# The second feed-forward product of the first layer as three fp32r products of high and low parts

**Profiler page.** One profiled execution on the slowest core, in us unless ns is written; L12 is line 12 of the kernel. 1 busy time (PEld: TensorE's weight loads), 2 busy tenths in 40 slices (PEclk: granted clock), 3 DMA queues, 4 the chain that ended last, 5 costly groups with the idle time before them and its releaser, 6 DMA issues.

```text
span 420.3 us, 7004 instructions; the slowest of 8 cores (413.8 to 420.3 us)
## 1 busy us (share of the span) xinstructions
PE 393.0 (93%) x2424; PEld 304.7 (73%) x2424; DVE 299.1 (71%) x893; ACT 219.5 (52%) x543; POOL 170.8 (41%) x188
## 2 busy tenths in 40 slices
PE   8899999898789999999999899999999998998896
PEld 3866875676458877776888677768886775787794
DVE  3314977979998689758949878698589767834543
ACT  1144413443898246469962644798347376833320
POOL 1000558765103999403505768033159600000490
PEclk9579999999789999999999999999999998999999
DMA  6854311000100030000042000006000000000011
GB/s 174 294 121 100 122 63 50 1 2 5 48 0 8 15 130 29 0 1 2 2 142 64 5 2 0 0 2 170 18 9 2 1 0 2 2 12 9 6 51 50
DMA packets 22195, 17.96 MB, mean 43 GB/s; under 512 B 9932, under 2 KB 20112, under 8 KB 22160
## 3 DMA queue, kind: packets, MB, share of 16 engines
q1 hardware_dynamic: 22160, 17.52, 13.9%
HBM read 14.37 MB, written 2.10 MB: 39 GB/s over the span
## 4 chain that ended last, share of the span: by engine, by line
PE 56%; DVE 20%; POOL 6%; DMA 5%; ACT 5%; issue 4%; SPq 1%; DVEq 0%; POOLq 0%; ACTq 0%
PE bank L976 10%; PE bank L998 9%; PE bank L868 5%; PE bank L852 5%; PE bank L884 4%; PE bank L935 4%; PE bank L805 4%; DMA half_shift<-f 4%; DVE share_b L1442 2%; PE bank L717 2%; POOL rn L1724 2%; DVE share_b L1421 2%; DVE ss L1404 2%; ACT share_a L1119 2%; DVE share_b L1419 2%
## 5 line engine op out<-in xcount | busy, mean ns | idle before, releaser
L805 PE MATMUL bank<-wqkv_sb,hTq 128*128 128x512 f32 x288 | 72.8, 401 | 1.5 <-DVE share_b L1421 1.0
L976 PE MATMUL bank<-hTf,w_sb 128*128 128x512 f32 (+1 forms) x330 | 66.7, 353 | 3.4 <-DVE hTf L1395 1.5
L1119 ACT ACTIVATE share_a<-share_a,lowest 128x256 f32<-128x256 f32 (+1 forms) x128 | 60.4, 476 | 11.6 <-DVE lowest L1454 11.4
L805 PEld LDWEIGHTS bank<-wqkv_sb,hTq 128*128 128x128 f32 x288 | 52.7, 188 | 15.7 <-DVE share_b L1421 3.1
L976 PEld LDWEIGHTS bank<-hTf,w_sb 128*128 128x128 f32 x330 | 52.5, 189 | 14.3 <-DVE hTf L1395 3.1
L1454 DVE CUSTOM_DVE_ANT_0 share_a<-bank,mask 128x256 f32<-128x256 f32 (+1 forms) x128 | 44.2, 384 | 12.9 <-PE bank L852 12.4
L1724 POOL TENSOR_TENSOR rn<-ss,minus_half 128x16 f32<-128x16 f32 x16 | 46.9, 2930 | 1.3
L1467 DVE TENSOR_SCALAR share_a<-share_a,rs 128x256 f32<-128x256 f32 (+1 forms) x128 | 42.0, 370 | 2.3
L868 PE MATMUL bank<-ident,share_a 128*128 128x128 f32 x224 | 37.2, 289 | 5.6 <-ACT share_b L1129 3.3
L868 PEld LDWEIGHTS bank<-ident,share_a 128*128 128x128 f32 x224 | 25.4, 144 | 19.1 <-issue 11.2
L1609 POOL TENSOR_TENSOR rstd<-mv,eps_t 128x2 f32<-128x2 f32 (+1 forms) x12 | 2.4, 196 | 90.4 <-DVEq L1552 67.3
(11 more groups left out here) (180 smaller groups left out, 753.0 us busy)
## 6 DMA issues: line engine op xcount, KB each, us to landing
w_st<-in_L_ffn_wqkv_dram SPq DMA_DIRECT2D x2, 1536.0 KB, 11.1
w_st<-in_L_ffn_w_dram SPq DMA_DIRECT2D x4, 640.0 KB, 4.0
w_sb<-in_L_ffn_w_dram SPq DMA_DIRECT2D x2, 640.0 KB
x<-in_L_attn_x_dram SPq DMA_DIRECT2D x2, 512.0 KB, 7.3
share_a<-in_L_wmod_dram SPq DMA_DIRECT2D x1, 1024.0 KB, 13.3
x_spill<-x SPq DMA_DIRECT2D x2, 512.0 KB, 3.1
attn_wT<-in_L_ffn_wo_dram SPq DMA_DIRECT2D x2, 512.0 KB, 4.8
w_st<-x_spill SPq DMA_DIRECT2D x2, 512.0 KB, 5.3
```

What stands on the lines that cost most here:

```text
L805: last = pe.matmul(ps[j][:], hTq[:, a, c, tile(t)], wqkv_sb[:, b, c, j * INNER:(j + 1) * INNER], start=(n == 0), stop=(n == len(TERMS) - 1))
L976: last = pe.matmul(w1_bank(o, k)[:, 0:width], w1_sb[:, b, q, at:at + P], hTf[:, a, q, tokens], start=(n == 0), stop=(n == len(TERMS) - 1))
L1119: act.activation(keys, keys, ACT.Exp, bias=lowest[:, k:k + 1], scale=-1.0, accum_out=sums[:, k:k + 1]).then_inc(exp_ready, 1)
```

**Starting point.**

| | value |
|---|---|
| time, median of 3 runs | 420.89 us (419.23 to 422.96) |
| the profiled execution's own time | 422.1 us |
| its span on the slowest core | 420.3 us |
| spans of the eight cores | 413.8 to 420.3 us |
| busy: TensorE, weight load, VectorE | 93%, 73%, 71% |
| busy: ScalarE, GpSimd | 52%, 41% |
| chain that ended last: TensorE, VectorE | 56%, 20% |
| chain, line 998 (the product with `w2`) | 9% |

**Reference program.**

```python
def _layer(x, wqkv, qs, ksc, wo, lg, lb, w1, b1, w2, b2):
    ...
    x = x + o @ wo
    h = shift_token(x)
    mu = h.mean(-1, keepdims=True)
    var = h.var(-1, keepdims=True)
    h = (h - mu) / jnp.sqrt(var + 1e-05) * lg + lb
    h = h @ w1 + b1
    a, g = jnp.split(h, 2, axis=-1)
    h = a * jax.nn.gelu(g, approximate=False)
    x = x + h @ w2 + b2
    return x
for l in range(DEPTH):
    x = _layer(x, wqkv[l], q_scale[l], k_scale[l], wo[l], ln_g[l], ln_b[l], w1[l], b1[l], w2[l], b2[l])
```

**Change tried.** In passes 0 and 1 the product with `w2` becomes high x high, high x low and low x high, all fp32r. ScalarE rounds each chunk of `u` to its high part, VectorE subtracts to get the low part, and `f_w2` waits for the low parts. The last chunk holds both parts of its 42 rows in one operand (rows 0 to 41 and 64 to 105), with `w2` laid out likewise, so it takes two products; a tile has 17. GpSimd splits the weights of the first layer before the rotation tables, and their load is issued earlier, right after the first `wqkv`. Passes 2 and 3 keep the fp32 product. The gated chunks of passes 0 and 1 move to the area of `oT_parts`, so the high parts written there by the next pass wait for `w2_filled`.

```diff
@@ -77,9 +81,12 @@
         wqkv_sb = sb("wqkv_sb", [P, 2, C, 3 * INNER], F32R)
         w1_sb = sb("w1_sb", [P, 2, C, W1COLS], F32R)
         wo_sb = sb("wo_sb", [P, PAIRS, D], F32R)
-        w2_sb = sb("w2_sb", [P, UC, D])
-
-        attn_wT_at = nc.sbuf_base
+        w2_at = base()
+        w2_raw = sb("w2_raw", [P, UC, D])
+        w2_low = over("w2_low", [P, UC, D], w2_at, F32R)
+        w2_sb = sb("w2_sb", [P, UC, D], F32R)
+
+        attn_wT_at = base()
         attn_wT = sb("attn_wT", [P, 3, C, D])
         wo_low = over("wo_low", [P, PAIRS, D], attn_wT_at, F32R)
         w_st = sb("w_st", [P, C * 3 * INNER])
@@ -106,19 +113,27 @@
         mod_bc = [sb(f"mod_bc{l}", [P, 4, D]) for l in range(LANES)]
 
 
+        hn_at = base()
         hn = sb("hn", [P, T, D])
+        hn_chunks = hn[:, :, :].rearrange("p (c t) d -> p c (t d)", c=2)
+        u_high_hn = over("u_high_hn", [P, 2, N], hn_at, F32R)
         half_shift = sb("half_shift", [P, T, P])
         hTq = sb("hTq", [P, 2, C, N + 4], F32R)
         hTf = sb("hTf", [P, 2, C, N], F32R)
         qT = sb("qT", [P, PAIRS, N])
         kT_area = sb("kT_area", [P, UC * N])
         v_sb = sb("v_sb", [P, T, INNER])
-        oT_high_at = nc.sbuf_base
+        oT_high_at = base()
         oT_parts = sb("oT_parts", [P, 2, PAIRS, N], F32R)
         oT = over("oT", [P, PAIRS, N], oT_high_at)
         x_sb = [over(f"x{l}", [P, T, D], oT_high_at + (PAIRS * N + l * T * D) * 4) for l in range(LANES)]
+        u_raw = over("u_raw", [P, 2 * PAIRS, N], oT_high_at)
+        u_more_at = base()
         u_more = sb("u_more", [P, HC - 2, N])
-        u_last = sb("u_last", [P, N])
+        u_high_more = over("u_high_more", [P, HC - 2, N], u_more_at, F32R)
+        u_rest_at = base()
+        u_rest = sb("u_rest", [P, N], F32R)
+        u_rest_whole = over("u_rest_whole", [P, N], u_rest_at)
 
 
         share_a = sb("share_a", [P, 4096])
@@ -271,10 +287,23 @@
             t0, t1 = spans(o)[s]
             return slice(t0 * P, t1 * P)
 
-        def u_chunk(o, c):
+        def u_high(o, c):
+            if c == HC:
+                return u_rest[:]
+            return u_high_hn[:, c] if c < 2 else u_high_more[:, c - 2]
+
+        def splits_u(o):
+            return o < LANES
+
+        def u_whole(o, c):
+            if splits_u(o):
+                return u_raw[:, c]
             if o == LAST:
                 return kT_area[:, c * N:(c + 1) * N]
-            return hn_chunks[:, c] if c < 2 else u_more[:, c - 2] if c < HC else u_last[:]
+            return hn_chunks[:, c] if c < 2 else u_more[:, c - 2] if c < HC else u_rest_whole
+
+        def u_low(o, c):
+            return oT_parts[:, c // PAIRS, c % PAIRS]
 
         def gel(o, k):
             return qT[:, k % 2] if o == LAST else gel_st[:, k % 2]
@@ -529,10 +558,15 @@
                 sp.dma_start(wo_st, wo[l].rearrange("(c p) n -> p c n", p=P)).then_inc(wo_raw, 16)
 
             def load_w2(l):
-                sp.dma_start(w2_sb[:, 0:HC], w2[l, 0:HC * P].rearrange("(c p) n -> p c n", p=P)).then_inc(w2_ready, 16)
-                sp.dma_start(w2_sb[0:REST, HC], w2[l, HC * P:HID]).then_inc(w2_ready, 16)
+                sp.dma_start(w2_raw[:, 0:HC], w2[l, 0:HC * P].rearrange("(c p) n -> p c n", p=P)).then_inc(w2_loaded, 16)
+                sp.dma_start(w2_raw[0:REST, HC], w2[l, HC * P:HID]).then_inc(w2_loaded, 16)
+                if l == 0:
+                    sp.dma_start(w2_raw[REST:GATE_AT, HC], w2[l, 0:GATE_AT - REST]).then_inc(w2_loaded, 16)
+                    sp.dma_start(w2_raw[GATE_AT:GATE_AT + REST, HC], w2[l, HC * P:HID]).then_inc(w2_loaded, 16)
+                    sp.dma_start(w2_raw[GATE_AT + REST:P, HC], w2[l, 0:GATE_AT - REST]).then_inc(w2_loaded, 16)
 
             load_raw_qkv(0)
+            load_w2(0)
 
             sp.dma_start(rope_st.rearrange("p j t d -> p (j t) d"), rope.rearrange("j (t p) d -> p (j t) d", p=P)).then_inc(late_loaded, 16)
             sp.wait_ge(padded, 1)
@@ -557,8 +591,6 @@
                     sp.wait_ge(g_x, 2)
                 sp.dma_start(x_spill[l].rearrange("(t p) d -> p t d", p=P), x_sb[l][:]).then_inc(x_spilled[l], 16)
 
-            load_w2(0)
-
             sp.wait_ge(w_st_cleared, 1)
             load_raw_w1(0)
             spill_x(0)
@@ -980,11 +1012,14 @@
 
 
                 if t == 0 and c0 == 0 and o % LANES == 0:
-                    pe.wait_ge(w2_ready, nth_load(o, 2))
+                    if splits_u(o):
+                        pe.wait_ge(w2_ready, 1)
+                    else:
+                        pe.wait_ge(w2_loaded, 16 * (5 + 2))
                 if t == 0 and o < LAST:
                     if c0 == 0:
                         pe.wait_ge(gelu_ready, nth(o, UC, HC))
-                    pe.wait_ge(u_ready, nth(o, UC, c1))
+                    pe.wait_ge(u_split if splits_u(o) else u_ready, nth(o, UC, c1))
                 elif c0 == 0 and o == LAST - 1:
                     if t == 1:
                         pe.wait_ge(f_ready, nth(o, 4, 1))
@@ -995,7 +1030,13 @@
                 for c in range(c0, c1):
                     if o == LAST and t % 2 == 0:
                         pe.wait_ge(u_ready, nth(o, UC, t // 2 * UC + c + 1))
-                    last = pe.matmul(w2_bank(o, t)[:, 0:D], u_chunk(o, c)[u_rows(c), tile(t)], w2_sb[u_rows(c), c, :], start=(c == 0), stop=(c == UC - 1))
+                    if not splits_u(o):
+                        last = pe.matmul(w2_bank(o, t)[:, 0:D], u_whole(o, c)[u_rows(c), tile(t)], w2_raw[u_rows(c), c, :], start=(c == 0), stop=(c == UC - 1))
+                        continue
+                    high, low = u_high(o, c)[:, tile(t)], u_low(o, c)[:, tile(t)]
+                    products = [(high, w2_sb), (high, w2_low)] + ([(low, w2_sb)] if c < HC else [])
+                    for n, (u, w) in enumerate(products):
+                        last = pe.matmul(w2_bank(o, t)[:, 0:D], u, w[:, c, :], start=(c == n == 0), stop=(c == HC and n == 1))
                 if c1 == UC:
                     last.then_inc(w2_filled, 1)
 
@@ -1156,6 +1197,8 @@
             def oT_high_part(o, w):
 
                 act.wait_ge(pv_filled, nth(o, 4, w + 1))
+                if o and splits_u(o - 1):
+                    act.wait_ge(w2_filled, nth(o - 1, 4, w + 1))
                 act.activation(oT_parts[:, 0, :, tile(w)], pv_bank[:].rearrange("p (m n) -> p m n", m=PAIRS), ACT.Copy).then_inc(oT_high, 1)
 
             def f_norm(o, s):
@@ -1213,6 +1256,18 @@
                     else:
                         rows = slice(GATE_AT, GATE_AT + REST)
                         act.activation(gel(o, k)[0:REST, tokens], bank[rows], ACT.Gelu, bias=b1_col[rows, layer, 2 * HC:2 * HC + 1]).then_inc(gelu_ready, 1)
+                    if c and splits_u(o):
+                        u_high_out(o, s, c - 1)
+                    if c == HC and splits_u(o):
+                        u_high_out(o, s, HC)
+
+            def u_high_out(o, s, c):
+
+                rows, tokens = u_rows(c), span(o, s)
+                act.wait_ge(u_ready, nth(o, UC, s * UC + c + 1))
+                if c == HC and o and s == 0:
+                    act.wait_ge(w2_filled, nth(o - 1, 4, 4))
+                act.activation(u_high(o, c)[rows, tokens], u_whole(o, c)[rows, tokens], ACT.Copy).then_inc(u_high_ready, 1)
 
             main_part(pieces(g_query=g_query, g_sim=g_sim, g_pT_tile=g_pT_tile, q_load=q_load, q_proj_k=q_proj_k, q_proj_v=q_proj_v, q_turn=q_turn, S=S,
                              last_oT=last_oT, f_norm=f_norm, f_turn=f_turn, f_w1=f_w1))
@@ -1574,8 +1629,19 @@
                     dve.wait_ge(gelu_ready, nth(o, UC, k + 1))
                     dve.wait_ge(w1_filled, nth(o, W1J, s * W1J + min(2 * c + 2, W1J)))
                     rows, job, b = (u_rows(c), 2 * c + 1, b1_col[:, layer, c:c + 1]) if c < HC else (u_rows(c), 2 * c, b1_col[0:REST, layer, 2 * HC:2 * HC + 1])
-                    dve.scalar_tensor_tensor(u_chunk(o, c)[rows, tokens], w1_bank(o, s * W1J + job)[rows, 0:width], b, gel(o, k)[rows, tokens],
+                    dve.scalar_tensor_tensor(u_whole(o, c)[rows, tokens], w1_bank(o, s * W1J + job)[rows, 0:width], b, gel(o, k)[rows, tokens],
                                              ALU.add, ALU.mult).then_inc(u_ready, 1)
+                    if c and splits_u(o):
+                        u_low_out(o, s, c - 1)
+                    if c == HC and splits_u(o):
+                        u_low_out(o, s, HC)
+
+            def u_low_out(o, s, c):
+
+                rows, tokens = u_rows(c), span(o, s)
+                dst = u_rest[GATE_AT:GATE_AT + REST, tokens] if c == HC else u_low(o, c)[:, tokens]
+                dve.wait_ge(u_high_ready, nth(o, UC, s * UC + c + 1))
+                dve.tensor_tensor(dst, u_whole(o, c)[rows, tokens], u_high(o, c)[rows, tokens].bitcast(F32), ALU.subtract).then_inc(u_split, 1)
 
             def f_w2(o, t):
 
@@ -1666,6 +1732,17 @@
                 if o == 0:
                     w1_low(0, 1)
 
+            def w2_parts():
+
```

(19 more changed lines are left out.)

**Forecast.** Where the change acts, TensorE was taken to bound the kernel, with ScalarE close behind. Keeping 1.2 us in each of two passes gave 420.9 - 2.4 = 418.5 us, range 415.5 to 422.5.

**Outcome.** Change in run time: -0.45%.

The kernel after the change takes 419.26 us (median of 20 runs, 417.32 at the lowest); the one before took 421.16 us in the same comparison. The ratio is 0.9955, with a 95% interval of 0.9936 to 0.9974: faster by 0.45%, about 1.9 us.

A forecast was written before the change was run, and what follows sets the result against it.

The forecast's parts named there:

- TensorE's relief: Products with `w2`: a tile falls from 2.6 to 3.2 us to 2.0, some 4.5 to 6.5 us over four tiles and two passes.
- What of it is kept: Attentions holding the changed products: 1.2 us of TensorE's saving is kept in each of two passes.
- upper bound of 2.2 us: Attention: ScalarE can follow TensorE by at most 3.5 - 1.3 = 2.2 us.
- 3.5 us of idle time on ScalarE: ScalarE's idle time until the attention's end adds to about 3.5 us, 1.35 of it in one wait.
- The late start: Behind the last gelu: two ScalarE copies and two VectorE subtractions make the exponentials start about 1.3 us later.
- TensorE's wait for the last low part: Attention: the third group of products waits some 0.3 us for the last low part.
- The weight split: GpSimd: about 1 us of copies and 5.5 us for six subtractions, 7 us inside 25.01 us of idleness, so free.
- The feared 2 us a pass: Strongest opposing case: VectorE's extra subtractions delay rotation and the banks' release some 2 us a pass; with later exponentials, 424.

**Why the prediction was right in its sum, and where its steps missed.**

**The main cause.** The change is worth 1.9 us because three fp32r products are cheaper than one fp32 product where TensorE alone held the chain, in two attentions, and because that gain ends where ScalarE and VectorE, which also start later by the added splitting, take the chain over. With the 17 products a tile but no splitting of `u` the two attentions shortened by 1.54 and 1.80 us against before; with the splitting they shortened by 1.40 and 0.88; a stretch of 0.35 us was added later. That is 3.3 us of gross gain, of which 1.4 us went back.

**TensorE's relief: right.** The prediction took 2.6 to 3.2 us a tile before and 2.0 after, together 4.5 to 6.5 us less. After the change the fp32r products of the second pass take 0.91 + 1.65 us for the first tile, 0.71 + 0.71 + 0.59 for the next, and TensorE's busy time over the whole kernel fell by 6.2 us. The Trainium skill, FP8 and Floating Point Precision, TensorE Precision Notes, says that true fp32 goes through the array four times, and the trace comes near that: 0.43 us for an fp32 product (two records) against 0.12 for an fp32r one of the same 128x256 shape, 3.6 times.

**What of it is kept: right in the sum, wrong in the shares.** Forecast were 1.2 us in each of two passes, 2.4 in all. Measured were 1.40 and 0.88, then 0.35 lost. That the rest is lost to ScalarE and VectorE was shown from both sides. With the products cut further, from 17 to six a tile, and the splitting kept, TensorE had 5.3 us less to do in each attention, and they took 44.21 and 44.81 us against 44.56 and 44.68. With six products and no splitting they took 42.79 and 42.30. So two chains run beside each other, TensorE's first products and the softmax that starts late. In the second pass either alone keeps the attention near 44.3 us (44.21 and 44.42). In the third the late start alone keeps it at 44.5, on the cores without a stretch of low clock, and TensorE's products alone at 43.76.

The 1.2 us a pass was no result of the prediction's own numbers. They gave an upper bound of 2.2 us, from 3.5 us of idle time on ScalarE less 1.3, and the step down to 1.2 had no reason given. The 3.5 us comes out of the trace of the kernel before only if it is counted up to 210 us; up to 206.1 us, where the transposes stand that mark the end of what was gained, it is 2.8, as ScalarE was busy 21.14 of these 23.90 us (182.2 to 206.1). Less 1.3 that makes 1.5, near the 1.40 kept, which is an estimate and not a measured limit. That the sum came within 0.8 us of the measured 419.26 us is in part luck.

**The late start: right in size for one pass, wrong in its place.** The prediction had the exponentials 1.3 us later, by two copies, and subtracted that from what ScalarE could follow. Measured were 1.44 us in the second pass and 2.21 in the third. What they cost, against the kernel without any splitting, was 0.14 and 0.92 us: in both cases some 1.3 us less than the delay, since TensorE's first products hold the attention in that time. With six products a tile, where they no longer do, the same delays cost 1.42 and 2.21 us, all of them. The prediction charged the whole 1.3 us beside 17 products. Leaving only the last two of six pairs unsplit brought the attentions to 44.42 and 43.89 us, against 44.42 and 43.76 with no pair split, so the four earlier pairs cost next to nothing there, and the projection stretches beside them did not move (33.93 to 33.94 and 34.10 to 34.12 us).

**The third pass's larger loss** was not in the prediction. There, GpSimd splits the second layer's `wo` just as VectorE makes the low part of chunk 3, ahead of the last gated chunk. The timeline of GpSimd and VectorE after the change in the third pass, and the same subtraction in the second pass below it (start us, us, engine, line, operation):

```profile
257.54 3.53 POOL L1752 TENSOR_TENSOR wo_low<-attn_wT,wo_sb 128x256 fp32r<-128x256 f32 x3
...
259.24 1.25 DVE L1644 TENSOR_TENSOR oT_parts<-u_raw,u_high_more 128x512 fp32r<-128x512 f32 x1
260.41 0.74 DVE L1632 SCALAR_TENSOR_TENSOR u_raw<-bank,b_col,share_a 42x512 f32<-42x512 f32 x1
...
179.95 0.68 DVE L1644 TENSOR_TENSOR oT_parts<-u_raw,u_high_more 128x512 fp32r<-128x512 f32 x1
```

The subtraction takes 1.25 us and not 0.68. That is 0.57 us of the 0.77 us by which the start is later than in the second pass. The remaining 0.2 us was not traced. With the last two chunks unsplit, this one subtraction stays, and the first exponential comes 2.85 us behind the first score product in the third pass and 2.16 in the second.

**TensorE's wait for the last low part: mis-sized.** Forecast were 0.3 us; the second pass shows none and the third 0.66:

```profile
262.58 0.38 PE L1039 MATMUL bank<-w_sb,u_high_more 128*128 128x256 f32 x1 [0.66 <-DVE u_rest L1644]
```

**The weight split: free, as forecast.** It was put at 7 us in a gap of 25; it takes 2.12 + 4.14 us, the copies twice and the subtractions three quarters of what was forecast. With the early load and the split alone, products unchanged, the kernel took 421.31 us beside 420.89 (ratio 1.0005, 0.9981 to 1.0028). The feared 2 us a pass by VectorE's extra subtractions did not come: the projection stretches stayed within 0.03 us in the two passes beside which they stand.

**What stays open.** The fourth pass's projections take 33.95 us and not 33.60, a loss that the prediction had no term for. In the chain the difference is one wait of VectorE between two of its own instructions, 0.44 us where it was 0.09. It shows in the two kernels in which all six chunks are split and in none of the four others (33.59 or 33.60 us). Why was not found.

**What to carry to other kernels.**

- When the engine that holds a stretch is relieved, look for who is nearly as busy there: in a 10 us window of the kernel before ScalarE stood at 9.60 and VectorE at 8.89 us, and a relief of some 3 us a stretch was worth 1.5 to 1.8 even without the splitting, and 0.9 to 1.4 with it.
- Taking one suspect away and finding nothing does not clear it. Here either of two parallel chains could go for 0.35 us or less in the second pass, and both together for 1.77. Test the pair.
- Work that is added behind the last input of a stage delays the next stage, and the same work beside earlier products was free here: the last two of six splits cost all but 0.13 us of what splitting cost in the attentions. A delay costs only what no other chain covers: 0.14 us of 1.44 beside 17 products a tile, 1.42 us beside six. Look also at what GpSimd does at that moment, if the added work reads two operands from SBUF.

**What the runs showed of the hardware.**

**VectorE beside GpSimd.** All 96 subtractions of `u` after the change (12 on each of eight cores, two operands from SBUF, 128x512 or 42x512) fall in two groups: 48 that no GpSimd operation overlapped took 0.669 to 0.687 us, and 48 that one overlapped took 0.859 to 1.246 us. The end follows GpSimd's. In all 48 it lies 0.55 us behind the end of a GpSimd operation that ran when the subtraction began: in the rows below, an addition of GpSimd ends at 176.42 us and the subtraction that began at 175.73 ends 0.55 us behind it, at 176.97.

```profile
175.12 1.30 POOL L1809 TENSOR_TENSOR share_b<-share_b 128x512 f32<-128x512 f32 x1
...
175.73 1.24 DVE L1644 TENSOR_TENSOR oT_parts<-u_raw,u_high_hn 128x512 fp32r<-128x512 f32 x1
```

That fits the Trainium skill, SBUF — State Buffer, "Who interferes with whom" and the summary's rule for the two engines together: a VectorE operation with two SBUF inputs and a GpSimd operation that reads SBUF cannot use their common port pair at once, so the later one waits until the first is done. The trace agrees: in another such pair the addition ends at 167.40 us and the subtraction, begun at 167.00, at 167.95, again 0.55 us behind it.

**Less work for TensorE, a lower clock.** With six products a tile and the splitting kept, the kernel was not faster than before (421.57 us), though its two attentions were 1.75 and 0.75 us shorter than before. In that trace the granted clock fell to 0.50, the 1.2 GHz level, inside these two attentions six times, on five of the eight cores; in the traces before and after the change it did so on none. The third pass's attention took 44.48 to 44.57 us on the three cores without such a stretch in it and 44.65 to 45.26 on the five with one. Three windows of one core of that kernel: the window, its length, the busy us of TensorE, weight load, VectorE, ScalarE and GpSimd with their instructions, the granted clock, DMA share and GB/s:

```profile
266.00:269.00 3.00, 1.37 (x10) 1.09 (x12) 2.93 (x16) 3.00 (x12) 0.00 (x0) 1.00 0.01 3
269.10:272.50 3.40, 3.40 (x17) 2.59 (x16) 2.35 (x12) 3.40 (x14) 0.42 (x1) 0.50 0.00 0
272.50:276.00 3.50, 3.50 (x36) 2.62 (x35) 3.46 (x12) 3.22 (x9) 3.50 (x6) 1.00 0.02 5
```

TensorE was busy 1.37 of 3.00 us while it waited for the softmax, then ran 3.4 us at half clock. That is in line with the Trainium skill, TensorE: Matmul & The Clock Gate, "What's actually happening", by which activity is what releases the throttle. Over all cores and the executions that the ratios use, the mean granted clock was 0.975 with six products and splitting (nine executions), 0.982 after the change (18) and 0.982 before (21). The mean core did get faster: 415.4 us against 416.8 before on the same chip. Only the slowest core of each execution, which sets the time, did not: 419.5 against 419.2 on average. That the lower clock is why is argued, not shown: with six products and no splitting it was 0.978 (four executions), with such stretches on five cores too, and the time was 415.05 us.
